# An involution on one core: dividing sums straight from the accumulator's banks, and letting ScalarE's exponential reorder the logits

**Profile.** One profiled execution on the slowest core, in us unless ns is written; L12 is line 12 of the kernel. 1 busy time (PEld: TensorE's weight loads), 2 busy tenths in 40 slices (PEclk: granted clock), 3 DMA queues, 4 the chain that ended last, 5 costly groups with the idle time before them and its releaser, 6 DMA issues. The chain is left out here.

```text
span 4288.5 us, 101124 instructions
## 1 busy us (share of the span) xinstructions
PE 3303.8 (77%) x42750; PEld 1610.0 (38%) x42750; DVE 2906.4 (68%) x2271; ACT 2023.1 (47%) x3304; POOL 1479.3 (34%) x748
## 2 busy tenths in 40 slices
PE   5548667787777787767588888988889888649997
PEld 1114333333333343333242434333343424236676
DVE  6137888988888888889684667566676847454412
ACT  1245554455544555544247454654646374533321
POOL 1147666776666866667300000000000000024342
PEclk9759888898888898889799999999999999869998
DMA  5511111111111111110211111112011100225453
GB/s 200 161 44 43 30 49 45 42 52 28 51 45 49 43 52 29 51 45 13 85 24 23 43 49 24 24 57 58 1 54 44 41 15 14 92 91 166 144 164 118
DMA packets 169630, 257.39 MB, mean 60 GB/s; under 512 B 81781, under 2 KB 128797, under 8 KB 166125
## 3 DMA queue, kind: packets, MB, share of 16 engines
q1 hardware_dynamic: 157120, 219.82, 16.8%
q0 software_dynamic: 11392, 31.02, 2.2%
q10 hardware_dynamic: 684, 0.05, 0.0%
HBM read 152.29 MB, written 79.27 MB: 54 GB/s over the span
## 5 line engine op out<-in xcount | busy, mean ns | idle before, releaser
L726 PE MATMUL ps<-prod,ident 32*32 32x504 f32 x17920 | 1063.0, 650 | 290.6 <-issue 243.2
L666 DVE TENSOR_TENSOR prod<-ps,win 128x3584 f32<-128x3584 f32 x280 | 1081.0, 3882 | 157.0 <-PE ps L726 134.2
L726 PEld LDWEIGHTS ps<-prod,ident 32*32 32x32 f32 x17920 | 423.6, 109 | 550.6 <-issue 491.0
L1652 POOL DMA_DIRECT2D ident<-in_ident x1 | 0.6, 576 | 1623.6 <-POOLq L880 1623.6
L704 PE MATMUL ps<-y,cw1bd 32*32 32x392 f32 x3136 | 337.0, 836 | 221.9 <-ACT y L579 173.1
L1121 ACT ACTIVATE phq<-ps 128x896 f32<-128x896 f32 x448 | 384.2, 917 | 200.7 <-PE ps L1384 200.0
L1219 DVE TENSOR_TENSOR phk<-kv 128x2048 f32<-128x2048 f32 (+1 forms) x200 | 455.6, 2281 | 0.5
L454 POOL TENSOR_TENSOR y<-a1w,x2w 128x1568 f32<-128x1568 f32 x98 | 320.8, 3274 | 360.6 <-PE ps L709 343.6
L464 POOL TENSOR_TENSOR ex<-lg,mx 128x1568 f32<-128x1568 f32 x98 | 425.7, 4371 | 30.5 <-DVE mx L652 30.3
L586 ACT ACTIVATE y<-ps,u2c,s2c 128x784 f32<-128x784 f32 x196 | 196.9, 1005 | 414.3 <-PE ps L709 414.3
L481 POOL TENSOR_TENSOR own_a<-ex,win 128x1792 f32<-128x1792 f32 x70 | 259.7, 3710 | 184.9 <-ACT ex L553 126.5
(11 more groups left out here) (252 smaller groups left out, 5141.9 us busy)
## 6 DMA issues: line engine op xcount, KB each, us to landing
win<-planes SPq DMA_DIRECT2D x14, 2480.0 KB, 9.6
pf<-pf_dram SPq DMA_DIRECT2D x392, 55.1 KB
qst<-qsp SPq DMA_DIRECT2D x96, 196.0 KB, 4.7
planes<-stage SPq DMA_DIRECT2D x7, 1984.0 KB, 7.2
xs<-in_x SPq DMA_DIRECT2D x8, 1568.0 KB, 21.5
conv_dram<-osb SPq DMA_DIRECT2D x56, 224.0 KB, 4.5
t<-in_x SPq DMA_DIRECT2D x28, 448.0 KB, 3.9
xn<-conv_dram SPq DMA_DIRECT2D x28, 448.0 KB, 6.3
```

The costliest lines, as they stand in the source:

```text
L666: v.tensor_tensor(o, w, xw, ALU.mult).then_inc(prod_ready, 1)
L726: mm = pe.matmul(ps[32 * h:32 * h + 32, 4 + r, 0:DENC], diag(ident, r), x[32 * r:32 * r + 32, h].rearrange("p s w -> p (s w)"), start=begi ...
```

**Starting point.**

| | before |
|---|---|
| median of 3 runs | 4292.08 us (4288.0 to 4302.88) |
| profiled execution | 4290.26 us, span 4288.5 us |
| TensorE, VectorE busy | 77%, 68% of the span |
| ScalarE, GpSimd busy | 47%, 34% |
| `prod` products on VectorE (L666) | 280 x 3882 ns |
| scaling of `osb` on VectorE (L639) | 14 x 17902 ns |
| `shift` on GpSimd (L464) | 98 x 4371 ns |
| exponential on ScalarE (L553) | 13 x 1503 ns between 1200 and 1440 us |
| copies of the sums on ScalarE (L548) | 28 x 1008 ns (median) |

**Task.**

```python
sub2 = x1[:, :, None] - unfold_patches(x2)            # 32 channels, 49 taps of a 7x7 window
...
y = relu(bn_eval(feat, ...))                          # per pixel and tap
y = conv1x1(y, cw1)
y = relu(bn_eval(y, ...))
wgt = conv1x1(y, cw2, cb2)                            # logits: (n, 32, 49, h * w)
wgt = softmax(wgt, axis=2)                            # over the 49 taps
...
for i in range(7):
    for j in range(7):
        patch = x3p[:, :, i:i + h, j:j + w].reshape(n, 32, 8, h, w)
        out = out + patch * wgt[:, :, idx][:, :, None]   # one weight serves 8 channels
        idx += 1
```

**Patch.** The ScalarE copies of the sums from PSUM to `osb` are gone. VectorE takes the reciprocal of the denominators in PSUM and then multiplies the sums in PSUM by it, writing `osb` once; both steps stand in one place, before the second pair of the next slot, and TensorE's first addition of a slot waits for both. GpSimd's `shift` now subtracts in place in `lg`, in pixel order, and no longer waits for `ex` to be free; the exponential reads `lg` and writes `ex` in tap order, and takes over the waits. Some places in the schedule move by one or two steps.

```diff
--- before.py
+++ after.py
@@ -330,15 +330,15 @@
 FREE_ROW = 2
 FREE_ROW_PAIRS = (FREE_ROW * K7 + 1) // 2
 CH_AT = [1 + c for c in range(NCH)]
-MAX_AT = [CH_AT[2 * i + 1] + 2 for i in range(K7)]
+MAX_AT = [CH_AT[2 * i + 1] + 3 for i in range(K7)]
 FOLD_AT = MAX_AT[-1]
 EXP_NOW = {FOLD_AT + 1: 0, FOLD_AT + 2: 1}
-EXP_NEXT = {2: 2, 4: 3, 6: 4, 7: 5, 9: 6}
-FIRST_AT = [0] + [2 * i for i in range(1, K7)]
-POOL_ORDER = [("z", 0), ("shift", 2), ("z", 1), ("shift", 3), ("shift", 4), ("z", 2), ("shift", 5), ("shift", 6), ("z", 3),
-              ("z", 4), ("own", 0), ("z", 5), ("own", 1), ("z", 6)] + [("own", k) for k in range(2, OWN - 1)]
-OWN_AT = [9, 11, 12, 13, 14, 15, 16, 17, 19]
-RECIP_AT, SCALE_AT = 2, 3
+EXP_NEXT = {2: 2, 4: 3, 6: 4, 8: 5, 10: 6}
+FIRST_AT = [0] + [2 * i - 1 for i in range(1, K7)]
+POOL_ORDER = [("z", 0), ("z", 1), ("shift", 2), ("shift", 3), ("z", 2), ("shift", 4), ("shift", 5), ("z", 3), ("shift", 6),
+              ("z", 4), ("z", 5), ("own", 0), ("own", 1), ("z", 6)] + [("own", k) for k in range(2, OWN - 1)]
+OWN_AT = [NPAIR_D - OWN + k for k in range(OWN)]
+SCALE_AT = 1
 
 
 class Blk:
@@ -419,7 +419,6 @@
         own_ready = sem("own_ready")
         own_used = sem("own_used")
         acc_done = sem("acc_done")
-        acc_out = sem("acc_out")
         divided = sem("divided")
         stored = sem("stored1")
         passed = sem("passed")
@@ -455,13 +454,7 @@
 
             def shift(b, i):
                 pool.wait_ge(maxed, b.n + 1)
-                if not b.early(1):
-                    pool.wait_ge(den_in, NPAIR_D * (b.n - 1) + FREE_ROW_PAIRS if i < FREE_ROW else NPAIR_D * b.n)
-                if i == FREE_ROW and not b.early(1):
-                    pool.wait_ge(own_ready, 2 * OWN * b.n)
-                l = lg[:, i].rearrange("p (h w) j -> p h j w", w=W)
-                m = mx[:].rearrange("p (h w) -> p h w", w=W).unsqueeze(2).broadcast_to([P, RW, K7, W])
-                pool.tensor_tensor(ex[:, i], l, m, ALU.subtract).then_inc(shifted, 1)
+                pool.tensor_tensor(lg[:, i], lg[:, i], mx[:].unsqueeze(2).broadcast_to([P, PW, K7]), ALU.subtract).then_inc(shifted, 1)
 
             def own(b, k):
                 t = ND + k
@@ -541,16 +534,13 @@
 
         @block.scalar
         def _(act):
-            def take(m, k):
-                act.wait_ge(acc_done, m + 1)
-                if not (isinstance(m, int) and m < 1):
-                    act.wait_ge(stored, 16 * RW * m)
-                act.activation(osb[:, :, 2 * k:2 * k + 2].rearrange("p s b w -> p b s w"),
-                               ps[:, 4 + 2 * k:6 + 2 * k, 0:DENC].rearrange("p b (s w) -> p b s w", w=W), ACT.Copy).then_inc(acc_out, 1)
-
             def expo(b, i):
                 act.wait_ge(shifted, b.q(i) + 1)
-                act.activation(ex[:, i], ex[:, i], ACT.Exp).then_inc(exped, 1)
+                if not b.early(1):
+                    act.wait_ge(den_in, NPAIR_D * (b.n - 1) + FREE_ROW_PAIRS if i < FREE_ROW else NPAIR_D * b.n)
+                    if i == ND // K7:
+                        act.wait_ge(own_ready, 2 * OWN * b.n)
+                act.activation(ex[:, i].rearrange("p h j w -> p h w j"), lg[:, i].rearrange("p (h w) j -> p h w j", w=W), ACT.Exp).then_inc(exped, 1)
 
             def tap_pair(p):
                 n = min(2, ND - 2 * p)
@@ -589,16 +579,13 @@
                     act.wait_ge(mm2, a.g(c) + 1)
                     i, h = c // 2, c % 2 * 2
                     if b and c % 2 == 0:
-                        act.wait_ge(shifted, b.q(i) + 1)
+                        act.wait_ge(exped, b.q(i) + 1)
                     act.activation(lg[:, i, h * W:(h + 2) * W].rearrange("p (h w) j -> p h (w j)", w=W), ps[:, 0:2, 0:CW],
                                    ACT.Identity, bias=par[:, CB2:CB2 + 1]).then_inc(logit, 1)
 
                 for u in range(NPAIR_D):
                     if a and u in CH_AT:
                         second(CH_AT.index(u))
-                    if u == 0 and b and not b.early(1):
-                        take(b.n - 1, 0)
-                        take(b.n - 1, 1)
                     if b and u + 2 < NPAIR_D:
                         weights(b, u + 2)
                     if b and u + 1 < NPAIR_D:
@@ -615,9 +602,6 @@
                     weights(a, 0)
                     weights(a, 1)
                     denominators(a, 0)
-                if not a:
-                    take(b.n, 0)
-                    take(b.n, 1)
 
             for g in range(B):
                 q = slice(32 * g, 32 * g + 32)
@@ -629,14 +613,16 @@
 
         @block.vector
         def _(v):
-            def invert(m):
-                v.wait_ge(acc_out, 2 * (m + 1))
-                v.reciprocal(den, osb[:, SHARE]).then_inc(divided, 1)
-
-            def scale(m):
+            def divide(m):
+                acc = ps[:, 4:8]
+                v.wait_ge(acc_done, m + 1)
+                v.reciprocal(den, acc[:, :, SHARE * W:DENC]).then_inc(divided, 1)
                 v.wait_ge(divided, 2 * m + 1)
-                o = osb[:, 0:SHARE]
-                v.tensor_tensor(o, o, den.unsqueeze(1).broadcast_to([P, SHARE, B, W]), ALU.mult).then_inc(divided, 1)
+                if not (isinstance(m, int) and m < 1):
+                    v.wait_ge(stored, 16 * RW * m)
+                v.tensor_tensor(osb[:, 0:SHARE].rearrange("p s b w -> p b s w"),
+                                acc[:, :, 0:SHARE * W].rearrange("p b (s w) -> p b s w", w=W),
+                                den.unsqueeze(2).broadcast_to([P, B, SHARE, W]), ALU.mult).then_inc(divided, 1)
 
             def slot(a, b):
                 def rowmax(i):
@@ -670,15 +656,12 @@
                         rowmax(MAX_AT.index(u))
                     if a and u == FOLD_AT:
                         fold()
-                    if b and not b.early(1) and u == RECIP_AT:
-                        invert(b.n - 1)
                     if b and not b.early(1) and u == SCALE_AT:
-                        scale(b.n - 1)
+                        divide(b.n - 1)
                     if b:
                         pair(u)
                 if not a:
-                    invert(b.n)
-                    scale(b.n)
+                    divide(b.n)
 
             slots(v, slot)
 
@@ -721,8 +704,8 @@
                 def add(x, begin, end):
                     for h in range(RW):
                         for r in range(B):
-                            if begin and h == 0 and r % 2 == 0 and not b.early(1):
-                                await_ge(acc_out, 2 * b.n - 1 + r // 2)
+                            if begin and h == 0 and r == 0 and not b.early(1):
+                                await_ge(divided, 2 * b.n)
                             mm = pe.matmul(ps[32 * h:32 * h + 32, 4 + r, 0:DENC], diag(ident, r), x[32 * r:32 * r + 32, h].rearrange("p s w -> p (s w)"),
                                            start=begin, stop=end, skip_group_check=True)
                     return mm
```

**Forecast.** The prediction took VectorE to pace the involution's slot of 126.5 us, with 108.3 us busy. Saving 17.3 us in each of 13 slots, 225 us in all, gave 4067 us, range 4025 to 4130.

**Outcome.** Faster: a run takes 6.2% less time than it did.

| | before | after |
|---|---|---|
| median of 8 runs | 4299.29 us (4287.77 to 4305.09) | 4032.61 us (4027.47 to 4039.49) |
| ratio | | 0.9385, 95% interval 0.9371 to 0.9399 |
| profiled span | 4288.5 us | 4033.5 us |
| one slot (first to last scaling's start, over 13) | 126.4 us | 108.6 us |
| granted clock between those two | 0.89 | 0.94 |

The slot lengths come from the start times of the scalings: (2071.3 - 427.6) / 13 and (1814.6 - 403.3) / 13.

A forecast was written before the change was run, and what follows sets the result against it.

The forecast's parts named there:

- 17.3 us in each of 13 slots: Involution loop: the slot falls from 126.5 to about 109 us through the shorter scaling, 225 us in all.
- The scaling waited for GpSimd: VectorE's scaling, 17.9 us on average, waits with both inputs in SBUF until GpSimd pauses; from PSUM, 1.9 to 2.0 us.
- Nearly all of VectorE's saving comes back: Of about 18.3 us taken out of VectorE's work in a slot, 17.3 us come off the slot.
- the low case of 148 us: Only TensorE's standstill behind the scaling, 11.35 us a slot, comes back: 148 us in all.
- TensorE's chunks have a pace of their own: TensorE's chunks, through ScalarE, keep their own pace, so not all of the 18.3 us need come back; no size given.
- that new wait at 1 to 2 us: TensorE's first addition of a slot has the division ahead of it, in place of ScalarE's copies: 1 to 2 us.
- GpSimd's subtraction falls towards 3.27 us: GpSimd's subtraction in one order falls from 4.27 us towards the other subtraction's 3.27 us, off the path.
- The exponential costs nothing: ScalarE's exponential is off the path if its scattered write costs nothing; no price given.
- The strongest other way: Division still waits for GpSimd, output and denominators being in SBUF; TensorE loses about 13 us a slot: about 4461 us.

**Why the prediction was right on the number and wrong on its parts.**

The forecast was 4067 us (4025 to 4130), faster with a chance of 0.95, and 4032.61 us was measured. The direction and the range held. The sum behind them did not: it took all of the gain from the scaling, 17.3 us in each of 13 slots, and the slot did fall by 17.9 us, but, adding the parts one after the other, from 10.0 us by the division, 11.0 by the places in the schedule, and 3.2 lost with the slower exponential. That 17.3 met 17.9 is luck: one term too large stood in for one that was missing. The whole gain, 267 us, is more than the forecast's 225 also because 24 us of it lie ahead of the first scaling.

**Main cause.** The moved places in the schedule gave the larger part, and neither half of the change that its title names accounts for most of the gain. With the new division alone the kernel took 4147.6 us, 136 us less than before (ratio 0.9675). With the moved places added, and still the old subtraction and exponential, it took 3992.8 us (0.9304), 155 us less again. With everything but the new division it took 4011.6 us (0.9356). The full change, in which ScalarE's exponential reorders the logits, took 4032.6 us (0.9385). Putting back only the place of ScalarE's first ReLU in the full change gave 4331.8 us. Two waits of TensorE went: the one behind the scaling that GpSimd held up, which either the new division or GpSimd's new order with its shorter subtractions ends, and the one for ScalarE's first ReLU, which the ReLU's earlier place ends. The places with the old division, subtraction and exponential together were not run.

**The scaling waited for GpSimd: right.** The forecast read from the timeline that the scaling, with both inputs in SBUF, ran for 20.23 us because GpSimd's work beside it had no gap. Making GpSimd wait once per slot for an otherwise unchanged scaling brought it to 2.02 us and the kernel to 4128.1 us. That is what the Trainium skill says in "SBUF — State Buffer", "Who interferes with whom": a VectorE instruction with two SBUF inputs contends with a GpSimd instruction that reads SBUF, and one with at most one SBUF input, outside the modes that use both ports, doesn't. The traces agree: 2.02 us from PSUM beside a busy GpSimd. They show more than a block for one instruction: in 11 of 13 slots the scaling of the kernel before outlasted four more GpSimd operations behind the one that it met, and ended 1.9 us after the last. "Waits until GpSimd pauses" is a little too strong, though: in the other two slots the scaling took 11.61 and 4.03 us and got its turn between two of GpSimd's operations, with no pause. Why there and not elsewhere stays open.

**Nearly all of VectorE's saving comes back: wrong.** The forecast turned 18.3 us of VectorE's time into 17.3 us of slot. It had the better term in hand, TensorE's standstill of 11.35 us, and used it only as the low case of 148 us. The runs sided with it. With the extra GpSimd wait VectorE got back 17.1 us a slot and the slot lost 12.5, as much as TensorE's standstills behind the scalings of the kernel before come to (161.9 us in 13 slots, 12.5 on average). With the division alone the slot lost 10.0: there TensorE's first addition also waits for the division, 4.5 us a slot (58.4 in 13) where it had waited 2.2 (28.0 in 13) for ScalarE. VectorE was the busiest engine, but during the long scaling TensorE went on with two chunks of the logits, which it then did not have to do later; what was lost was only the time in which it had nothing at all. With the division alone VectorE's idle time behind TensorE rose from 106.7 to 175.4 us (between 430 and 1800 us).

**The schedule's places: missing.** The forecast's only word on them was that TensorE's chunks have a pace of their own. The trace of the kernel before shows what they do. Timeline of ScalarE and TensorE in it:

```profile
1250.67 0.91 ACT L593 ACTIVATE lg<-ps,par 128x784 f32<-128x784 f32 x1 [0.20 <-PE ps L718]
1251.49 1.50 ACT L553 ACTIVATE ex<-ex 128x1568 f32<-128x1568 f32 x1
...
1252.89 1.50 ACT L579 ACTIVATE y<-y 128x1568 f32<-128x1568 f32 x1
...
1254.63 1.49 PE L704 MATMUL ps<-y,cw1bd 32*32 32x392 f32 x9 [2.95 <-ACT y L579]
```

The next row of taps can't enter TensorE until the ReLU is done, and the ReLU stands behind an exponential that TensorE isn't waiting for: 2.95 us of standstill. But the exponential is only half of it. A later row of the same slot has none ahead of the ReLU:

```profile
1277.39 1.50 ACT L579 ACTIVATE y<-y 128x1568 f32<-128x1568 f32 x1
...
1279.14 1.49 PE L704 MATMUL ps<-y,cw1bd 32*32 32x392 f32 x9 [1.55 <-ACT y L579]
```

TensorE still stands for 1.55 us, the ReLU's own length. The slot has three waits of the long kind and two of the short, 11.7 us in all; between 430 and 1800 us there are 64, together 131.8 us. The change asks for the ReLU one pair earlier, so that it is done when TensorE gets there, and no longer behind the exponential. In the changed kernel:

```profile
1201.88 1.50 ACT L569 ACTIVATE y<-y 128x1568 f32<-128x1568 f32 x1
...
1206.84 3.24 ACT L543 ACTIVATE ex<-lg 128x1568 f32<-128x1568 f32 x1
...
1207.20 1.49 PE L687 MATMUL ps<-y,cw1bd 32*32 32x392 f32 x9 [0.16 <-issue]
```

The ReLU of the chunk at 1207.20 was done at 1203.38. TensorE starts at 1207.20 without waiting for it, beside the exponential. The wait divided over the slots, 12 us with the division alone, is about what the places gave, 11.0 us. How much of those is the ReLU's place and how much GpSimd's new order was not split in that setting; in the full change the ReLU's place alone decides over 299 us.

**The two halves overlap.** In the changed kernel with the old division and its copies put back, the scaling took 2.01 us in a 2.75 us pause that GpSimd's new order leaves, and the kernel took 4011.6 us. So beside the rest of the change the new division gave nothing. A slot was even 2.6 us shorter without it; in the slots looked at TensorE's first addition waits 2.91 us there and 6.33 us behind the reciprocal and the scaling. The intervals of the two times overlap (0.9313 to 0.9399, 0.9371 to 0.9399), so for the whole kernel this loss is not settled. The forecast put that new wait at 1 to 2 us. It measured 6.3 us a slot (82.1 in 13), against 2.2 in the kernel before: 4.1 us more.

**GpSimd's subtraction falls towards 3.27 us: right, and more.** It fell from 4371 to 2956 ns. The Trainium skill, "GPSIMD Engine Reference", "Performance pitfalls for Q7 kernels", gives about half as much again per element for reads of SBUF at a stride over 8 bytes, for kernels that one writes for GpSimd's own cores. The built-in subtraction here agrees with it: its old form, which read at a stride of 28 bytes, took 1.48 times as long as the new one, which also works in place.

**The exponential costs nothing: wrong.** It went from 1503 to 3232 ns. The forecast had made it a condition ("if its scattered write costs nothing") and put no price on it. 1.73 us seven times a slot are 12.1 us of ScalarE, of which the slot took up 3.2: 105.4 us with the old subtraction and exponential, 108.6 with the new ones. Between 430 and 1800 us TensorE's wait for ScalarE's second ReLU rose from 0.6 to 63.5 us with them and its wait for the division from 50.9 to 75.8, while its wait for GpSimd's products fell from 45.3 to 11.6. Reading at a stride and writing in rows is no better: the exponential took 3159 ns and the kernel 4037.3 us. The page "SBUF — State Buffer" of the Trainium skill ("Door 1: The DMA port swizzle") speaks of a penalty for each access in a new 16-byte line; both orders have one such side, and neither took 1.50 us.

**The strongest other way**, a division that still waits for GpSimd and costs TensorE 13 us more a slot (4461 us), did not happen: the longest of the 14 scalings took 2026 ns.

**What to carry to other kernels.**

Price a wait by what the engine that ends last does in it: with the scaling's wait gone, some 17 us a slot saved on the busiest engine were worth 10.0 to 12.5 us, and TensorE's standstills in the trace, 12.5 us on average, had said so. Take the average over all slots and not one slot's. In a diff, cost every changed place in an engine's list by what it puts ahead of a needed step, even where the title doesn't name it. And compare a stretch that lacks the supposed cause, as the slot without scaling here: it was 8.7 us shorter as well.

**What was not expected of the hardware.**

- A scaling that met a GpSimd run of several operations mostly did not get its turn between them: 19.96 to 21.89 us in 11 of 13 slots, for 2.0 us of work, and 2.02 us as soon as GpSimd paused. Twice it did, at 11.61 and 4.03 us, and then the subtraction beside it took longer, 6.09 us in place of 4.3 in the first.
- An exponential of 1568 elements from SBUF to SBUF took 1.50 us in place and 3.16 or 3.23 us with a stride on either side, while GpSimd's subtraction got 1.41 us shorter in place and without its stride. Moving a reordering moves its cost, here to an engine that pays 1.73 us for it.
- TensorE's granted clock rose with fewer standstills, from 0.89 to 0.94 over the slots, and the mean addition from 650 to 630 ns. In the kernel before it was 1.00 between 1219 and 1228 us, and 0.68 between 1241.5 and 1249 us, right after TensorE had stood for 11.35 us. Its levels are 2.4 and 1.2 GHz, so 0.68 means that it spent more than half of that stretch at the lower one. So this standstill cost more than its own length. How much of the 267 us came this way was not separated; TensorE's busy time from the first to the last scaling, for nearly the same work, fell from 1198 to 1165 us. The windows of the kernel before, with the columns of PE, PEld, DVE, ACT and POOL busy, clock and DMA:

```profile
1219.00:1228.00 9.00, 6.61 (x153) 2.75 (x136) 9.00 (x1) 6.13 (x8) 9.00 (x4) 1.00 0.08 25
1241.50:1249.00 7.50, 7.14 (x136) 3.81 (x136) 7.50 (x4) 2.42 (x4) 0.42 (x1) 0.68 0.01 2
```
